# Phase A's output projection gathered to once per four batches, phase B's threshold tries moved up one tile, and a wider equality test

## The chip, the cores and the metric

One core of a Trainium2 chip runs the whole program as one launch. The metric is the device time of one execution in microseconds (us); the time given is the median of three executions. The profile is one further execution, recorded by the hardware profiler; its span runs from its first to its last instruction. Engines are named as in the profile: PE is TensorE's matmul, PEld its weight load, DVE is VectorE, ACT is ScalarE, POOL is GpSimd and SP is SyncE, which issues the DMAs here.

## The reference, cut to what matters

```python
x = x + xattn(layernorm(x), ctx, mask)   # phase A: 16 query heads on 4 key heads, RMS-normed q and k
x = x + ffn(layernorm(x))                # phase B
x = x + w8a8_xattn(layernorm(x), ...)    # phase C: quantised attention
x = x + mixed_factors(x)                 # phase C
...
# phase A, end:  out (100 tokens x 16 heads*128) @ Wo (2048 x 512)
...
# phase B:
z = x_flat @ ternary_quant(W_syn).T + b_syn          # 2048 hidden units
k = max(1, int(N * (1.0 - TARGET_SPARSITY)))          # 204
topv, _ = jax.lax.top_k(z, k)
thresh = topv[:, -1:]
hidden = jnp.where(z >= thresh, jax.nn.relu(z), 0.0)
out = hidden @ ternary_quant(W_out).T + b_out
return layernorm(x + out, gamma, beta)
```

x is 32 batches of 100 tokens by 512; ctx is 32 batches of 361 by 512. All is float32 at the edges. Each row of 2048 hidden values keeps its 204 largest.

## The kernel before, in words

Three phases run one after the other, each in a block of its own, and hand x over through the DRAM arrays `x1` and `x2`. Phase C is not touched.

**Phase A** (`phase_a`, L113) goes in groups of four batches (GB = 4), eight groups. `order_a` (L67) writes out by hand the order in which PE does its units; `step` (L558) issues one unit. A group begins with 16 query heads for its four batches together: a unit `q` is eight matmuls with 400 tokens moving (L588), `qss` sums squares (L596), ACT takes a root (L319), DVE a reciprocal (L470), POOL multiplies (L249). Then come four batches j of four steps i, one step for each key head: scores `S` (L633), softmax on DVE and ACT, four transposes `T` (L641), and the product with the values `PV` of the step before (L651), whose result DVE copies over the queries in `qo` (`evict_pv`, L474). Between these units PE prepares the keys and values of the next batch: context transposes `cT` (L568; evicted by ACT for even chunks, L260, and by DVE for odd ones, L406), then `K` (L606) and `V` (L622). In step i = 0 the unit `K(n, 0)` needs all four `cT` evicted.

The unit `out` (L654 to L662) is the output projection of one batch: for each of the 16 heads the batch's 100 tokens of `qo` are the weights and 512 columns of `wo` move, in two passes for float32, 32 instructions into the bank `av`. It stands in step i = 0 of the following batch, between the last `cT` and `K(n, 0)`; that of the fourth batch stands at the end of the group, behind the first two queries `qn` of the next group. DVE adds the result to a residual tile in `evict_out` (L481), and SP stores it to `x1` (L221), waits for that store, and loads the residual of the batch after next (L224). The residual tile has two slots of one batch.

**Phase B** (`phase_b`, L694) goes over 25 tiles t of 128 rows; z of two tiles is kept, in alternating slots. For a tile's threshold ACT runs a pass over 2048 columns (`evaluate`, L887) that counts how many z lie above a guess; DVE turns the count into the next guess (`next_try`, L1010 and L1011). There are six such passes, started by `first_try` (L1001, L1002). Then `extract` (L1013) masks z below the guess (L1018), takes the eight largest (L1020) and picks the threshold among them by the count (L1023). `verify` (ACT, L892) sums the sign of z minus the threshold; `check` (DVE, L1032) compares the sum with the one value 2*204 - 1 - 2048, PE sums the rows that differ (`count_bad`, L1206), and DVE loads that number into a register and branches: with any such row it runs a fall-back of 25 rounds of Max8 over the tile (L1038 to L1050). `hide` (L1060) makes the hidden layer of the tile before.

Each engine has its own hand-written order in `tile`: ACT L903, DVE L1098, PE L1214. In DVE's the tries of tile t stand between the work of its neighbours: `hide` and `check` of t - 1, `norm_first` (L968, L970) and `norm_rest` (L975 to L980) of t + 2, `evict_z` (L990, L993) of t + 1, and `residual`, `post_first` (L1071 to L1075) and `post_rest` (L1079, L1082) of t - 2. PE's order is `hidden_in` of t + 1 (32 matmuls, L1182), `count_bad` of t - 1 after the second quarter, transposes of the hidden layer (`hidden_turn`, L1192) and of x (`turn`, L1171, waits for L980), and `hidden_out` of t - 1 (32 matmuls, L1201), which waits until `post_first` of t - 2 has emptied its bank (L1071):

```python
def tile(t, k, prev, prev2, more_z, more_ln):      # PE, L1214
    ...
        hidden_in(t + 1, 0)
        hidden_in(t + 1, 1)
    if prev:
        count_bad(t - 1)
    ...
        hidden_out(t - 1)
```

## Time and profile before

| what | value |
|---|---|
| median of 3 executions | 4893.52 us (4891.33 to 4894.11) |
| the profiled execution's own time | 4893.51 us |
| its span | 4891.2 us |
| PE busy | 4415.5 us, 90% |
| DVE busy | 2835.3 us, 58% |
| ACT busy | 1947.4 us, 40% |
| phase A's last `out` ends | about 2638 us after the span's start |
| phase B's tiles | about 2719 to 3394 us |

Busy times count the union of an engine's instructions; matmuls are pipelined, so what one costs is the distance from its start to the next start, not its own length. In a row of a timeline the first number is the start in us from the span's beginning, the second the length, then the engine, the line, the operation, output and inputs, the count of merged instructions, and in brackets how long the engine had been idle before it and what ended that.

### The profile page before, as it was taken

The numbers are of one execution on the slowest core, as the hardware profiler recorded it, in microseconds if no ns is written. First come the engines' busy times: TensorE is split into PE (matmuls) and PEld (weight loads), VectorE is DVE, ScalarE is ACT, GpSimd is POOL, SyncE is SP. The second block draws the span as 40 slices with busy tenths as digits, with TensorE's granted clock in tenths as the row PEclk, the third lists the DMA queues.
The fourth block names the chain that finished last, engine by engine and source line by source line (L and its number), as shares of the span: only waits on it lengthen the run. The fifth ranks groups of instructions, "written<-read, shape, count | busy, mean of one in ns | idle before, by whom it ended". The sixth has DMA issues, their size and how long they took to land. (4 is left out here: it accounts for less than half of the span.)

```text
span 4891.2 us, 64408 instructions
## 1 busy us (share of the span) xinstructions
PE 4415.5 (90%) x19386; PEld 2369.9 (48%) x19386; DVE 2835.3 (58%) x6599; ACT 1947.4 (40%) x4308; POOL 485.5 (10%) x412
## 2 busy tenths in 40 slices
PE   7999999999999999999996789886899999999998
PEld 4554544445444454554553344443455555555554
DVE  6446445464464464644644788885466565656565
ACT  2333323333333233333333666663344444444444
POOL 1001001010010010100100111112200000000000
PEclk9999999999999999999997899998899999999999
DMA  3000000000000000000002000002211011100110
GB/s 120 17 20 11 26 20 17 19 11 17 20 10 26 20 17 12 18 17 20 10 13 96 11 32 32 26 32 75 91 32 30 25 31 31 32 27 27 31 32 9
DMA packets 73138, 141.85 MB, mean 29 GB/s; under 512 B 7450, under 2 KB 10750, under 8 KB 71765
## 3 DMA queue, kind: packets, MB, share of 16 engines
q1 hardware_dynamic: 72916, 139.19, 9.4%
q8 instruction: 104, 1.70, 0.2%
q14 instruction: 118, 0.96, 0.1%
HBM read 119.51 MB, written 19.66 MB: 28 GB/s over the span
## 5 line engine op out<-in xcount | busy, mean ns | idle before, releaser
L329 ACT ACTIVATE a_p<-a_p,a_low 100x361 f32<-100x361 f32 x512 | 301.9, 590 | 574.2 <-DVE a_low L491 573.6
L660 PE MATMUL a_av<-a_wo,a_qo 128*100 128x512 f32 x1024 | 448.5, 596 | 2.4 <-DVE a_qo L474 1.3
L588 PE MATMUL a_pj<-a_xT,a_wq 128*128 128x400 f32 x1024 | 368.7, 505 | 20.8 <-DVE a_qo L466 19.9
L633 PE MATMUL a_sc<-a_kn,a_qo 128*100 128x361 f32 x1024 | 367.2, 482 | 22.1 <-DVE a_low L491 22.1
L606 PE MATMUL a_pj<-a_wk,a_cT 128*121 128x512 f32 x768 | 361.5, 615 | 16.8 <-ACT a_cT L260 10.0
L887 ACT ACTIVATE b_sgn<-b_w_raw,b_nt 128x2048 bf16<-128x2048 f32 x150 | 300.0, 2000 | 182.7 <-DVE b_nt L1002 136.3
L1201 PE MATMUL b_o<-b_w_out,b_hT 128*128 128x512 f32 x800 | 351.6, 598 | 18.9 <-DVE b_y L1071 18.9
L1794 DVE CUSTOM_DVE_ANT_0 c_p<-c_sc,c_mask 100x361 f32<-100x361 f32 x512 | 251.2, 528 | 173.0 <-PE c_sc L1957 172.7
L1922 PE MATMUL c_pj<-c_cT,c_wkT 128*128 128x361 f32 x1024 | 340.7, 476 | 11.1 <-DVE c_cT L1691 6.4
L1925 PE MATMUL c_pj<-c_wvT,c_cT 128*121 128x512 f32 x768 | 346.5, 594 | 0.0
L622 PE MATMUL a_pj<-a_wv,a_cT 128*121 128x512 f32 x768 | 346.2, 594 | 0.0
L284 ACT COPY a_pT<-a_tb 121x300 f32<-121x300 f32 x256 | 102.1, 399 | 610.5 <-PE a_tb L641 610.5
L470 DVE RECIPROCAL a_rs<-a_rs 128x400 f32<-128x400 f32 x128 | 338.3, 2648 | 1.5 <-ACT a_rs L319 1.5
L1542 ACT ACTIVATE c_p<-c_p,c_low 100x361 f32<-100x361 f32 x512 | 302.6, 594 | 3.3 <-DVE c_low L1794 2.9
L660 PEld LDWEIGHTS a_av<-a_wo,a_qo 128*100 128x100 f32 x1024 | 169.5, 167 | 264.5 <-issue 254.1
L651 PE MATMUL a_av<-a_pT,a_v 121*128 121x400 f32 x768 | 283.6, 505 | 0.9 <-issue 0.6
L481 DVE TENSOR_TENSOR a_x_res<-a_av,a_x_res 100x512 f32<-100x512 f32 x32 | 22.1, 692 | 451.3 <-PE a_av L660 451.3
L588 PEld LDWEIGHTS a_pj<-a_xT,a_wq 128*128 128x128 f32 x1024 | 195.9, 192 | 174.5 <-DVE a_qo L466 24.4
L240 POOL TENSOR_TENSOR a_kb<-a_kb,a_k_ss 121x512 f32<-121x512 f32 x96 | 97.2, 1041 | 1771.6 <-DVE a_k_ss L424 1771.6
L641 PEld LDWEIGHTS a_tb<-a_ident,a_p 100*121 100x121 f32 x1536 | 204.6, 185 | 137.0 <-issue 89.2
L491 DVE CUSTOM_DVE_ANT_0 a_p<-a_sc,a_mask 100x361 f32<-100x361 f32 x512 | 253.7, 524 | 15.5 <-PE a_sc L633 9.7
L1966 PEld LDWEIGHTS c_tb<-c_ident,c_p 100*121 100x121 f32 x1536 | 193.2, 186 | 136.2 <-issue 69.9
(241 smaller groups left out, 6958.3 us busy)
## 6 DMA issues: line engine op xcount, KB each, us to landing
a_c_in<-in_ctx_dram SPq DMA_DIRECT2D x32, 484.0 KB
c_c_in<-in_ctx_dram SPq DMA_DIRECT2D x32, 484.0 KB
c_f_in<-in_L_ffn_factors_dram SPq DMA_DIRECT2D x8, 1024.0 KB, 5.4
a_c_in<-in_ctx_dram SPq DMA_DIRECT2D x32, 238.0 KB
c_c_in<-in_ctx_dram SPq DMA_DIRECT2D x32, 238.0 KB
a_x_in<-in_x_dram SPq DMA_DIRECT2D x8, 800.0 KB
a_x_res<-in_x_dram SPq DMA_DIRECT2D x32, 200.0 KB
x<-a_x_res SPq DMA_DIRECT2D x32, 200.0 KB
```

The lines of the kernel that those rows point to most:

```text
L329: nc.scalar.activation(p[:, r, 0:E], p[:, r, 0:E], ACT.Exp, bias=low[:, r:r + 1], scale=-1.0, accum_out=tot[:, r:r + 1]).then_inc(exp_set, 1)
L470: nc.vector.reciprocal(rs[:, (h - 1) % 2, :], rs[:, (h - 1) % 2, :]).then_inc(qr_set, 1)
L588: last = nc.tensor.matmul(pj_bank(part, u)[:, 0:GT], wq[:, c, h * HD:(h + 1) * HD], xT[:, c, :], start=c == 0, stop=c == DC - 1)
L606: last = nc.tensor.matmul(pj_bank(part, u)[0:EW, :], cT[:, c, e * EW:(e + 1) * EW], wk[:, c, :], start=c == 0, stop=c == DC - 1)
L622: last = nc.tensor.matmul(pj_bank(part, u)[0:EW, :], cT[:, c, i * EW:(i + 1) * EW], wv[:, c, :], start=c == 0, stop=c == DC - 1)
L633: nc.tensor.matmul(sc[r % 2][0:S, 0:E], qo[:, h, j * S:(j + 1) * S], kn[:, j % 2, i, :], start=True, stop=True).then_inc(s_full, 1)
L660: last = nc.tensor.matmul(av[0:S, :], qo[:, h, j * S:(j + 1) * S], wo[:, h, :], start=h == 0, stop=h == NH - 1)
L887: nc.scalar.activation(sgn[:], z[k], ACT.Sign, bias=nt[:, 0:1], accum_out=esum[:]).then_inc(e_set, 1)
L1201: mm = nc.tensor.matmul(ob[:], hT[:, m, :], w_out[:, m, :], start=m == 0, stop=m == NC_ - 1)
L1542: nc.scalar.activation(p[:, i % 2, r, 0:E], p[:, i % 2, r, 0:E], ACT.Exp, bias=low[:, i % 2, r:r + 1], scale=-1.0, accum_out=tot[:, k, h:h ...
L1922: last = nc.tensor.matmul(pj_bank(part, u)[:, 0:E], wkT[:, c, i * P:(i + 1) * P], cT[:, c, 0:E], start=c == 0, stop=c == DC - 1)
L1925: last = nc.tensor.matmul(pj_bank(part, u)[0:EW, :], cT[:, c, i * EW:(i + 1) * EW], wvT[:, c, :], start=c == 0, stop=c == DC - 1)
```

## The change

In phase A the unit `out` is gone from the batches. At the end of a group four units `oT` stand behind the last `PV`: `oT(c)` takes 128 columns of `wo` for each head as the weights and moves all 400 tokens of `qo`, into a bank of `pj`; DVE copies the result to `oT` (in the memory of `xn`), a unit `o(c)` transposes it back in four pieces into a bank of `tb`, and DVE adds that to a residual tile that now holds four batches. The first queries of the next group stand just before and just behind `o(3)`. SP stores four batches at once, waits for that store, and loads four residuals at once.

In phase B `extract` of tile t issues the first guess of tile t + 1 before its own mask pass, the second between mask and Max8, and the third after the threshold; `norm_first` moves ahead of `check`, `low_half` ahead of `extract`, and each remaining try stands one place later among the other work. On ACT `verify` of t - 1 stands behind the second pass in place of the first, and `ln_root` behind the third. `check` tests the sum against a range (two instructions into two columns, two matmuls on PE) so that a value equal to the threshold on either side does not lead to the fall-back.

```diff
                 todo += fill_b[i]
-            if i == 0 and j:
-                todo.append(("out", j - 1))
             if i == 0 and ahead:
...
             todo += [("T", j, i, 0), ("T", j, i, 1)]

...
     todo.append(("PV", GB - 1, KV - 1))
-    if part == 1:
-        todo += queries[1]
-    return todo + [("out", GB - 1)]
+    queries_first, queries_next = (queries[1][:1], queries[1][1:]) if part == 1 else ([], [])
+    todo += [("oT", 0), ("oT", 1), ("o", 0), ("oT", 2), ("o", 1), ("oT", 3), ("o", 2)]
+    return todo + queries_first + [("o", 3)] + queries_next
...
 def phase_a(nc, x, ctx, mask, Wq, bq, Wk, bk, Wv, bv, Wo, qn_w, kn_w, x1):

...
-        x_in, xn = sb("x_in", [S, GB, D]), sb("xn", [S, GB, D])
+        x_in, xn_oT = sb("x_in", [S, GB, D]), sb("xn_oT", [P, GB * D])
+        xn = xn_oT[0:S, :].rearrange("p (j d) -> p j d", j=GB)
+        oT = xn_oT[:, 0:DC * GT].rearrange("p (c s) -> p c s", c=DC)
         stats, mv, rstd = sb("stats", [S, GB, 6]), sb("mv", [S, GB, 2]), sb("rstd", [S, GB])
...
         qo = sb("qo", [P, NH, GT])

...
         pT = sb("pT", [EW, EN, HPK, S])
-        x_res = sb("x_res", [S, 2, D])
+        x_res = sb("x_res", [S, GB, D])
...
         kv_in, q_in, o_in, x_ld, made, const = sem("kv_in"), sem("q_in"), sem("o_in"), sem("x_ld"), sem("made"), sem("const")
-        c_ld, r_ld, r_st = ([sem(f"{n}{k}") for k in range(2)] for n in ("c_ld", "r_ld", "r_st"))
+        c_ld = [sem(f"c_ld{k}") for k in range(2)]
+        r_ld, r_st, res_set = sem("r_ld"), sem("r_st"), sem("res_set")
         passed = sem("passed")
...
         stats_set, mv_set, std_set, rstd_set, xn_set = (sem(n) for n in ("stats_set", "mv_set", "std_set", "rstd_set", "xn_set"))

...
         pick = lambda kinds: Numbers(*([u for u in o if kinds(u)] for o in orders))
-        in_tb = lambda b: (lambda u: u[0] in ("xTn", "cT", "kT", "T") and u[-1] % 2 == b)
+        in_tb = lambda b: (lambda u: u[0] in ("xTn", "cT", "kT", "T", "o") and u[-1] % 2 == b)
         tn = [pick(in_tb(0)), pick(in_tb(1))]
-        pjn = pick(lambda u: u[0] in ("qn", "q", "K", "V"))
+        pjn = pick(lambda u: u[0] in ("qn", "q", "K", "V", "oT"))
         scn = pick(lambda u: u[0] == "S")
-        avn = pick(lambda u: u[0] in ("PV", "out"))
+        avn = pick(lambda u: u[0] == "PV")
         pj_bank = lambda part, key: pj[(pjn.index[part][key] + (pjn.lead if part else 0)) % 2]
...
         LAST = NB // GB - 1

...
-            def load_residual(b, k):
-                sp.dma_start(x_res[:, k, :], x[bass.ds(b, 1), :, :].rearrange("o s d -> (o s) d")).then_inc(r_ld[k], 16)
+            def load_residual(g):
+                sp.dma_start(x_res[:], x[bass.ds(g * GB, GB)].rearrange("b s d -> s b d")).then_inc(r_ld, 16)
...
             load_context(0, 0)

...
                         sp.dma_start(dst, src).then_inc(loaded, 16)
-            load_residual(0, 0)
-            load_residual(1, 1)
             load_context(1, 1)
+            load_residual(0)
...
                 for j in range(GB):

...
                         sp.dma_start(x_in[:], x[bass.ds(g * GB + GB, GB)].rearrange("b s d -> s b d")).then_inc(x_ld, 16)
-                    sp.wait_ge(av_free, avn.at(part, g, ("out", j)) + 2)
-                    sp.dma_start(x1[bass.ds(b, 1), :, :].rearrange("o s d -> (o s) d"), x_res[:, k, :]).then_inc(r_st[k], 16)
-                    sp.wait_ge(r_st[k], (g * 2 + j // 2 + 1) * 16)
-                    if part == 1 or j < GB - 2:
-                        load_residual(b + 2, k)
+                sp.wait_ge(res_set, (g + 1) * DC)
+                sp.dma_start(x1[bass.ds(g * GB, GB)].rearrange("b s d -> s b d"), x_res[:]).then_inc(r_st, 16)
+                sp.wait_ge(r_st, (g + 1) * 16)
+                if part == 1:
+                    load_residual(g + 1)
...

...
-                def evict_out(j):
-
-                    dve.wait_ge(av_full, avn.at(part, g, ("out", j)) + 1)
-                    dve.wait_ge(r_ld[j % 2], (g * 2 + j // 2 + 1) * 16)
-                    nc.vector.tensor_tensor(x_res[:, j % 2, :], av[0:S, :], x_res[:, j % 2, :],
-                                            ALU.add).then_inc(av_free, 1)
+                def evict_out(c):
+                    key = ("oT", c)
+                    dve.wait_ge(pj_full, pjn.at(part, g, key) + 1)
+                    nc.vector.tensor_copy(oT[:, c, :], pj_bank(part, key)[:, 0:GT]).then_inc(pj_free, 1)
+
+                def add_out(c):
+
+                    b = c % 2
+                    if c == 0:
+                        dve.wait_ge(r_ld, (g + 1) * 16)
+                    dve.wait_ge(t_full[b], tn[b].at(part, g, ("o", c)) + 1)
+                    at = x_res[:, :, c * P:(c + 1) * P]
+                    nc.vector.tensor_tensor(at, tb[b][0:S, :].rearrange("p (j d) -> p j d", j=GB), at, ALU.add).then_inc(t_free[b], 1)
+                    dve.wait_ge(t_free[b], tn[b].at(part, g, ("o", c)) + 1)
+                    dve.sem_inc(res_set, 1)
...
                     ahead = part == 1 or j < GB - 1

...
                         normalise(i, 1)
-                        if i == 0 and j:
-                            evict_out(j - 1)
                         if i == 0 and ahead:
...
                         evict_probs(part, g, j, i, 1)

...
                 evict_pv(GB - 1, KV - 1)
-                evict_out(GB - 1)
+                evict_out(0)
+                for c in range(1, DC):
+                    evict_out(c)
+                    add_out(c - 1)
+                add_out(DC - 1)
...

...
                     last.then_inc(av_full, 1)
-                elif kind == "out":
-                    _, j = u
-                    if part == 1 and j == 0:
+                elif kind == "oT":
+                    _, c = u
+                    if part == 1 and c == 0:
                         pe.wait_ge(o_in, 16 * O_LOADS)
-                    pe.wait_ge(av_free, avn.at(part, g, u) + 1)
+                    pe.wait_ge(pj_free, pjn.at(part, g, u) + 1)
                     for h in range(NH):
-                        last = nc.tensor.matmul(av[0:S, :], qo[:, h, j * S:(j + 1) * S], wo[:, h, :], start=h == 0,
+                        if c == 0 and h == NH - HPK:
+                            pe.wait_ge(av_free, avn.at(part, g, ("PV", GB - 1, KV - 1)) + 2)
+                        last = nc.tensor.matmul(pj_bank(part, u)[:, 0:GT], wo[:, h, c * P:(c + 1) * P], qo[:, h, :], start=h == 0,
                                                 stop=h == NH - 1)
-                    last.then_inc(av_full, 1)
+                    last.then_inc(pj_full, 1)
+                elif kind == "o":
+                    _, c = u
+                    b = c % 2
+                    pe.wait_ge(pj_free, pjn.at(part, g, ("oT", c)) + 3)
+                    pe.wait_ge(t_free[b], tn[b].at(part, g, u))
+                    for j in range(GB):
+                        last = nc.tensor.transpose(tb[b][0:S, j * P:(j + 1) * P], oT[:, c, j * S:(j + 1) * S], ident[:])
+                    last.then_inc(t_full[b], 1)
...
                 step(0, 0, u)

...
         below, top, pick8, idx, thr, cut, bad = (sb("below", [P, N]), sb("top", [P, WINDOW]), sb("pick8", [P, WINDOW]), sb("idx", [P, 1]),
-                                                 sb("thr", [P, 1]), sb("cut", [P, 1]), sb("bad", [P, 1]))
+                                                 sb("thr", [P, 1]), sb("cut", [P, 1]), sb("bad", [P, 2]))
         flag = sb("flag", [1, 1], mybir.dt.int32)
...
         h, hT = sb("h", [P, N]), sb("hT", [P, NC_, P])

...
                 evaluate(t, k, 0)
+                evaluate(t, k, 1)
                 if prev:
                     verify(t - 1, 1 - k)
-                evaluate(t, k, 1)
+                evaluate(t, k, 2)
                 if more_ln:
                     ln_root(t + 2)
-                evaluate(t, k, 2)
                 if prev:
...
                     evict_hidden(t - 1, 1)

...
-            def extract(t, k):
+            def extract(t, k, more_z):
...
                 link(nc.vector.tensor_scalar(cut[:], nt[:], -1.0, None, ALU.mult))
+                link(nc.vector.tensor_scalar(idx[:], esum[:], -0.5, TOPK - N / 2, ALU.mult, ALU.add), wait=False)
+                if more_z:
+                    first_try(t + 1)
                 link(nc.vector.scalar_tensor_tensor(below[:], z[k], cut[:], z[k], ALU.is_lt, ALU.mult), wait=False)
-                hold(dve, thr_a, t * 4 + 2, passed)
+                if more_z:
+                    next_try(t + 1, 0)
+                hold(dve, thr_a, t * 4 + 3, passed)
                 link(nc.vector.max(top[:], below[:]), wait=False)
-                nc.vector.tensor_scalar(idx[:], esum[:], -0.5, TOPK - N / 2, ALU.mult, ALU.add).then_inc(thr_a, 1)
                 dve.wait_ge(thr_a, t * 4 + 4)
...
                 nc.vector.tensor_scalar(cut[:], thr[:], 0.0, None, ALU.max).then_inc(flag_set, 1)
+                if more_z:
+                    next_try(t + 1, 1)
...
                 dve.wait_ge(v_set, t + 1)
-                nc.vector.tensor_scalar(bad[:], vsum[:], float(2 * TOPK - 1 - N), None, ALU.not_equal).then_inc(bad_set, 1)
+                nc.vector.tensor_scalar(bad[:, 0:1], vsum[:], float(2 * TOPK - 2 - N), None, ALU.is_lt).then_inc(bad_set, 1)
+                nc.vector.tensor_scalar(bad[:, 1:2], vsum[:], float(2 * TOPK - N), None, ALU.is_gt).then_inc(bad_set, 1)
                 dve.wait_ge(bad_full, t + 1)
...
                 hold(dve, flag_set, t * 3 + 3, passed)

...
                     hide(t - 1, 1 - k)
-                next_try(t, 0)
+                if more_ln:
+                    norm_first(t + 2)
                 if prev:
                     check(t - 1, 1 - k)
-                if more_ln:
-                    norm_first(t + 2)
-                next_try(t, 1)
                 if more_z:
                     evict_z(t + 1, 1 - k, 0)
+                next_try(t, 2)
                 if prev2:
...
                     norm_rest(t + 2)
-                next_try(t, 2)
                 if more_z:
                     evict_z(t + 1, 1 - k, 1)
+                next_try(t, 3)
                 if prev2:
                     post_first(t - 2)
-                next_try(t, 3)
                 if more_z:
                     evict_z(t + 1, 1 - k, 2)
+                next_try(t, 4)
                 if prev2:
                     post_rest(t - 2)
-                next_try(t, 4)
                 if more_z:
                     evict_z(t + 1, 1 - k, 3)
-                extract(t, k)
-                if more_z:
-                    first_try(t + 1)
                 if more_ln:
                     low_half(t + 2)
+                extract(t, k, more_z)
...
             first_try(0)
+            next_try(0, 0)
+            next_try(0, 1)
             tiles(dve, tile)
...
             residual(TILES - 2)

...
             def count_bad(t):
-                pe.wait_ge(bad_set, t + 1)
-                nc.tensor.matmul(tb[0][0:1, 0:1], bad[:], ones[:, 0:1], start=True, stop=True).then_inc(bad_full, 1)
+                pe.wait_ge(bad_set, 2 * t + 2)
+                nc.tensor.matmul(tb[0][0:1, 0:1], bad[:, 0:1], ones[:, 0:1], start=True, stop=False)
+                nc.tensor.matmul(tb[0][0:1, 0:1], bad[:, 1:2], ones[:, 0:1], start=False, stop=True).then_inc(bad_full, 1)
...
             for n in range(ZB):

```

## Rows read from the trace of the kernel before

**Rows 1.** Stages: phases A and B; length, then busy PE, PEld, DVE, ACT, POOL, clock, DMA.

```profile
0.00:2640.00 2640.00, 2456.85 (x8064) 1293.72 (x8064) 1383.67 (x3037) 824.40 (x1909) 230.40 (x231) 0.98 0.07 21
...
2720.00:3400.00 680.00, 589.77 (x2109) 283.50 (x2107) 526.19 (x1102) 429.43 (x545) 127.72 (x103) 0.97 0.08 28
```

**Rows 2.** PE in order of time, batch 1 of the third group.

```profile
820.22 13.98 PE L660 MATMUL a_av<-a_wo,a_qo 128*100 128x512 f32 x32
834.03 3.60 PE L606 MATMUL a_pj<-a_wk,a_cT 128*121 128x512 f32 x8
```

**Rows 3.** Stretches, columns as in rows 1: a seam, batch 0, a whole batch.

```profile
1038.90:1041.00 2.10, 2.09 (x3) 1.18 (x4) 2.10 (x2) 0.00 (x0) 0.00 (x0) 0.50 0.42 110
...
769.20:772.00 2.80, 2.79 (x4) 1.21 (x5) 0.49 (x2) 0.00 (x0) 0.00 (x0) 0.50 0.00 0
...
812.30:875.80 63.50, 61.04 (x210) 31.76 (x209) 28.44 (x85) 19.49 (x51) 3.04 (x3) 1.00 0.11 32
```

**Rows 4.** PE in order of time, from one group into the next.

```profile
1038.91 4.49 PE L588 MATMUL a_pj<-a_xT,a_wq 128*128 128x400 f32 x8 [3.09 <-DVE a_qo L466]
...
1043.91 2.85 PE L588 MATMUL a_pj<-a_xT,a_wq 128*128 128x400 f32 x8
1046.60 0.83 PE L596 MATMUL a_ssb<-a_sq,a_ones 128*128 128x400 f32 x2
```

**Rows 5.** PE in order of time, one tile of phase B.

```profile
3006.99 0.19 PE L1206 MATMUL b_t<-b_ones,b_bad 128*1 128x1 f32 x2
...
3013.48 0.65 PE L1171 MATMUL b_x<-b_ident,b_xn 128*128 128x128 f32 x4 [1.86 <-DVE b_xn L980]
3013.97 1.04 PE L1192 MATMUL b_t<-b_ident,b_h 128*128 128x128 f32 x8
3015.83 11.43 PE L1201 MATMUL b_o<-b_w_out,b_hT 128*128 128x512 f32 x26 [0.83 <-DVE b_y L1071]
```

**Rows 6.** DVE in order of time, batch 1 of the third group.

```profile
820.21 0.54 DVE L406 COPY a_cT<-a_tb 128x363 f32<-128x363 f32 x1
```

**Rows 7.** DVE in order of time, the same tile of phase B.

```profile
3006.41 0.15 DVE L1032 TENSOR_SCALAR b_bad<-b_vsum 128x1 f32<-128x1 f32 x1 [0.97 <-ACT b_sgn_v L892]
...
3008.64 0.69 DVE L968 BATCH_NORM_STATS2 b_stats<-b_x_in 128x6 f32<-128x512 f32 x1 [1.28 <-issue]
...
3009.58 0.12 DVE L1010 TENSOR_SCALAR b_off<-b_esum 128x1 f32<-128x1 f32 x1
...
3015.04 0.73 DVE L1071 SCALAR_TENSOR_TENSOR b_y<-b_o,b_scale,b_xr 128x512 f32<-128x512 f32 x1
...
3016.87 0.12 DVE L1010 TENSOR_SCALAR b_off<-b_esum 128x1 f32<-128x1 f32 x1
...
3019.52 0.15 DVE L1010 TENSOR_SCALAR b_off<-b_esum 128x1 f32<-128x1 f32 x1 [0.24 <-ACT b_sgn L887]
3019.71 0.93 DVE L1011 SCALAR_TENSOR_TENSOR b_nt<-b_off,b_step_w,b_nt 128x1 f32<-128x1 f32 x1
```

**Rows 8.** PE in order of time, batch 0 of the third group.

```profile
769.21 5.26 PE L606 MATMUL a_pj<-a_wk,a_cT 128*121 128x512 f32 x8 [1.24 <-ACT a_cT L260]
```

**Rows 9.** The reciprocals' line: counts, then ns min/median/max, first and last start.

```profile
L470 DVE RECIPROCAL a_rs<-a_rs x128: 2594/2653/2655, 59.9 to 2399.1; 128x400 f32<-128x400 f32 x128
```

**Rows 10.** PE in order of time, the end of phase A.

```profile
2622.23 15.75 PE L660 MATMUL a_av<-a_wo,a_qo 128*100 128x512 f32 x32 [0.67 <-DVE a_qo L474]
```

**Rows 11.** DMA issues by size, with median us to landing.

```profile
x<-b_yo SPq DMA_DIRECT2D x25, 256.0 KB, 2.1
...
b_w_raw<-in_L_ffn_W_out_dram SPq DMA_DIRECT2D x4, 1024.0 KB, 5.2
```

**Rows 12.** ACT in order of time, the first pass of a tile in phase B.

```profile
3002.30 2.00 ACT L887 ACTIVATE b_sgn<-b_w_raw,b_nt 128x2048 bf16<-128x2048 f32 x1 [5.66 <-DVE b_nt L1002]
```

**Rows 13.** The Max8 passes' line, columns as in rows 9.

```profile
L1020 DVE MAX8 b_top<-b_below x25: 2294/2295/2296, 2737.3 to 3362.7; 128x8 f32<-128x2048 f32 x25
```

**Rows 14.** PE in order of time, batch 3 of the third group.

```profile
947.16 1.47 PE L568 MATMUL a_tb<-a_ident,a_c_in 121*128 121x121 f32 x6 [6.20 <-ACT a_pT L284]
```

## The prediction, made before the changed kernel ran

> **What bounds the kernel now.** I read the busy times by stage first. Phase A is 2457 of 2640 us PE and half DVE; phase B's 680 us are 590 PE, 526 DVE and 429 ACT [rows 1]. One engine sets the pace of A, a ring of three that of B. So a change in A is priced in PE's starts, and one in B along whichever ring of waits closes last. Then I read PE in order of time. A unit `out` takes 13.81 us from its start to that of the `K` behind it (820.22 to 834.03) [rows 2]; there are 32, 24 within a group and eight at the ends. A whole batch with one takes 63.5 us, in which DVE is busy 28.4 [rows 3]: without `out` about 50 are left, still far above DVE's need, so PE keeps the pace.
>
> **Phase A, removed.** Per group four `out`, 4 x 13.81 = 55.2 us, and what stands behind the fourth: 3.09 us in which PE waits for the bank of the first query, which DVE frees only after it has added that `out`, and 4.49 - 2.85 = 1.64 us because the next eight matmuls start at a granted clock of 0.50, the lower level of 1.2 GHz [rows 3, 4]. Together 60.0.
>
> **Phase A, added.** `oT` has as many instructions as `out` had, 32 for each of four chunks, but 400 columns move and not 512. The nearest row is the queries' matmul of the same shape: eight in 2.69 us (1043.91 to 1046.60) [rows 4], 0.336 each; 128 x 0.336 = 43.0. The four `o` are 16 transposes. Four of phase B's go in 0.49 (3013.48 to 3013.97) and are 0.65 long [rows 5]; so 2.0 to 2.6, and I take 2.0, since a start-to-start time is what a queue of them costs. DVE's four copies of `oT` and four adds are each like the 0.54 of [rows 6] or the 0.73 of [rows 7], 5 us in all, beside PE's 45; without that cover they would cost those 5. The thirteenth head of `oT(0)` waits for the last `PV` copy behind 24 matmuls, 8 us: covered.
>
> What loses its cover is `K(n, 0)`. It needs the last context eviction, which ends on DVE at 820.21 + 0.54 = 820.75 [rows 6], 0.53 after `out` could start, plus a handover of 0.06 (y ends on DVE at 3015.77, PE starts at 3015.83) [rows 5, 7]. I take 0.6 for each of three `K` per group, 23 in all, as the last batch prepares no successor. Bounds: 0, and 2.9 from batch 0, which has no `out` there today: 1.24 of waiting and 5.26 in place of 3.60 [rows 2, 8]. I take the near end: these very rows show when the eviction ends, and batch 0 has other waits ahead.
>
> At the seam `oT(3)`, `o(2)`, `qn(0)`, `o(3)`, `qn(1)` follow one another, and DVE's last add lies beside `qn(1)`, so the 3.09 and the 1.64 go. Late next is DVE's first reciprocal: ACT's root now comes behind `qn(1)` and no longer beside `out`, and the query stage runs at the pace of the reciprocals. No row shows by how much; bounds 0 and one reciprocal, 2.65 [rows 9]; I take the middle, 1.3.
>
> SP now waits for the fourth add, stores 800 KB, waits for that, loads 800 KB; queued behind is the next group's first context, needed a query stage and a batch later. Nothing waits for it. On ACT and POOL nothing of A is moved past other work.
>
> Per group 60.0 - (43.0 + 2.0 + 1.8 + 1.3) = 11.9, seven times: 83. In the last group the last `out` runs slow, 15.75 behind 0.67 of idle [rows 10]: removed 41.4 + 16.4 = 57.8; added 43.0 + 2.0 + 1.9 for the same slow start + 1.2 for two `K` + the tail. The tail is one more copy with its handovers, 1.0, and a store of 800 KB in place of 200: 256 KB land in 2.1 us and 1024 KB (a load) in 5.2 [rows 11], so 600 KB more are 2.4. Net 57.8 - 51.5 = 6. **Phase A: -89 us.**
>
> **Phase B.** ACT idles 5.66 us before a tile's first pass, waiting for the first guess [rows 12]. Filling that looks worth 25 x 5.66 = 140 us, but ACT isn't in the ring that closes last. That ring is: PE counts the bad rows (3006.99), DVE reads the number, branches and works down its list to y (done 3015.77), PE starts `hidden_out` (3015.83), then two quarters of `hidden_in`, then counts again [rows 5, 7]. On PE's leg nothing is changed. On DVE's leg two tries stand before and after; only `norm_first` leaves it, 3008.64 to 3009.58 = 0.94 [rows 7]. The second test's matmul adds 0.1 (two of one column are 0.19 long [rows 5]); its DVE instruction lies beside PE. So 0.84 for each of the 21 tiles with all neighbours: 18. The last tile is a bare chain of passes, two of them now done ahead while `hide` and `verify` move into it: I count one pass, 2.0 [rows 12]. **Phase B: -20.**
>
> DVE's own ring is the check on this. It loses its wait for `verify`, 0.97, since that pass ends under `hide` and `norm_first`. But the fifth guess (3019.52) waits for a pass that stands on ACT behind `y_root`, which waits for `post_first` (3015.04 to 3016.87); today DVE spends `post_rest` beside that pass, and afterwards it doesn't, so the 0.24 grows to about 1.1. The 0.93 of the instruction behind it [rows 7] may stay or shrink to the 0.2 of its like. Net -0.1 to -0.8 per tile. If the slow 0.93 hits a second guess, it is +0.6. Bounds for B: a loss of 15, and a gain of 25 x 2.7 = 67, PE's own waits per tile (1.86 + 0.83 [rows 5]), if all went.
>
> **The equality test.** 25 Max8 for 25 tiles [rows 13]: a fall-back would add 26, so none ran, and accepting equal values removes nothing here. Gain 0.
>
> **The sum.** 4893.5 (the profiled execution's own time, 2.3 above its span and equal to the median) - 89 - 20 = 4784.
>
> **A rule weighed.** Behind 3.09 us without work PE's clock is granted at 0.50 [rows 3, 4]; behind 1.86 us in phase B four transposes still go in 0.49 [rows 5]. By these, waits of 0.6 at `K` leave the 2.4 GHz alone, and the sum stays 4784. The Trainium skill ("TensorE: Matmul & The Clock Gate", section "A second HAM failure mode: psum-queue depth-cycling") says that frequent small idles between groups of matmuls can make the clock fall and rise over and over, which speaks against taking the filler out. By that rule the sum would be rival 1's.
>
> **Rivals.**
> 1. The waits at `K` bring the low clock each time. Price: 5.26 - 3.60 = 1.66, x 23 = 38: 4822. For it: batch 0's `K` stands at 0.50 behind a wait of 1.24 [rows 3, 8]. Against: that batch has more idle ahead. 12%.
> 2. DVE's ring closes phase B, -2 in place of -20: 4802. For it: the rings are within 0.7 us of each other. 18%.
> 3. PE's waits in phase B vanish: -67 in place of -20: 4737. Against: `turn` still waits for x behind the flag. 6%.
> 4. Slower. Place: each of the 23 `K`. Today DVE and ACT use `out` to catch up; without it the wait could be of the kind at 947.16, 6.20 us behind DVE's backlog [rows 14], with 1.66 of slow clock after it: 7.9 x 23 = 181 in place of 14, so 4784 + 167 = 4951. It decides from (109 + 14) / 23 = 5.3 us a `K` on. Against: DVE needs 28.4 us in a batch of 50 [rows 3], and the backlog at 947 is the layer norm's, once a group. 5%.
> 5. The change doesn't do all it says: the seam keeps its stall, because DVE's list there is longer by eight instructions, 7 x 4.7 = 33: 4817. (The wider test as the real source is excluded by [rows 13].) 7%.
>
> **How the numbers follow.** The forecast keeps 52%, within 4770 to 4800 by its own bounds (transposes 5, reciprocal 9, some of `K` 10). Rivals 1, 2 and 5 carry the range up to 4824, the unknown part of phase B's gain down to 4760; outside are rivals 3 and 4 and the far ends, about 2 in 10. About 0.2% (10 us) is what a measurement of this kernel can tell from no change. Every case but rival 4 is faster by more; 2 in 100 are for several misses together: faster 0.93, same 0.02, slower 0.05.
>
> **What would show it.** Right: L660 gone and its successor near 344 us busy for 1024 matmuls of 400 columns; phase A shorter by some 89; `K` waiting about 0.6; the first query behind the seam without its 3.09; phase B's Max8 nearer together by 0.8 than now, (3362.7 - 2737.3) / 24 = 26.06 [rows 13]; ACT's 5.66 gone; the test's row without the 0.97. Wrong: `K` rows of 5 us (rival 1), a wait well over 1.1 at the fifth guess (rival 2), or a granted clock in phase A under the 0.98 of [rows 1].

## The result, and the profile after

The changed kernel takes 4958.15 us (median of 4, 4957.07 to 4959.33) against 4893.82 us of the kernel before beside it (4 runs, 4891.33 to 4898.04): a ratio of 1.0132, interval 1.0117 to 1.0147. It is 64 us slower, where the forecast was 109 us faster. The profiled execution took 4958.11 us, its span is 4955.1 us against 4891.2.

Three rows of the page: busy time per engine, then the 40 slices for PE and its granted clock.

```profile
PE 4347.5 (88%) x19564; PEld 2414.1 (49%) x19564; DVE 2958.0 (60%) x6735; ACT 1957.7 (40%) x4308; POOL 484.0 (10%) x412
...
PE   7999999999999999999985908998699999999998
...
PEclk9999999999999999999996959999899999999999
```

PE does less than before (4347.5 against 4415.5 us) and the kernel is longer: PE waits more. The slices show where: one slice behind phase A's end in which PE is at 0. By stage, with the columns of [rows 1]:

```profile
0.00:2594.00 2594.00, 2387.31 (x8192) 1336.90 (x8192) 1398.61 (x3069) 823.71 (x1909) 230.05 (x231) 0.97 0.07 22
2673.00:3464.00 791.00, 595.67 (x2160) 287.05 (x2158) 631.81 (x1204) 441.20 (x545) 125.78 (x99) 0.89 0.07 23
...
2851.60:2984.40 132.80, 0.80 (x4) 0.18 (x2) 122.24 (x79) 0.00 (x0) 0.00 (x0) 0.52 0.00 0
```

The third row is the answer to the sign: for 132.8 us DVE alone works; ACT and POOL stand still, and PE but for 0.80 us. DVE in order of time says what it does there:

```profile
2850.60 0.14 DVE L1062 CAST b_flag<-b_t 1x1 int32<-1x1 f32 x1 [0.96 <-PE b_t L1233]
2851.61 1.23 DVE L1066 COPY b_below<-b_w_raw 128x2048 f32<-128x2048 f32 x1 [0.86 <-DVE b_flag L1062]
2853.00 2.29 DVE L1069 MAX8 b_top<-b_below 128x8 f32<-128x2048 f32 x1 [0.16 <-issue]
...
2982.08 2.35 DVE L1078 SCALAR_TENSOR_TENSOR b_h<-b_w_raw,b_cut 128x2048 f32<-128x2048 f32 x1
```

This is the fall-back: the flag comes from PE, the branch is taken, and 25 rounds of Max8 and replacement follow. It ran for one tile; before, for none [rows 13].

The balance, from the first instruction of each phase: phase A ends (DVE's first instruction of phase B) at 2595.14 us instead of 2641.79, 46.7 earlier. Phase B, from there to DVE's first instruction of phase C, takes 870.8 us instead of 757.3, 113.5 more; without the 132.8 it would be 19.3 shorter. Phase C differs by 3 us. Together -46.7 + 113.5 - 3 = +64. So two things were left to explain: why the fall-back ran, and why phase A gave 47 and not 89.

For the second, PE at the same seam as [rows 4], now behind the last `o`:

```profile
1015.06 0.60 PE L682 MATMUL a_tb<-a_ident,a_xn_oT 128*100 128x128 f32 x4
1015.49 2.85 PE L599 MATMUL a_pj<-a_xT,a_wq 128*128 128x400 f32 x8
1018.18 0.83 PE L607 MATMUL a_ssb<-a_sq,a_ones 128*128 128x400 f32 x2
1020.31 2.95 PE L599 MATMUL a_pj<-a_xT,a_wq 128*128 128x400 f32 x8 [1.29 <-DVE a_qo L466]
1026.54 0.91 PE L607 MATMUL a_ssb<-a_sq,a_ones 128*128 128x400 f32 x2 [3.27 <-ACT a_rs L319]
1027.29 4.54 PE L599 MATMUL a_pj<-a_xT,a_wq 128*128 128x400 f32 x8
1031.66 0.83 PE L607 MATMUL a_ssb<-a_sq,a_ones 128*128 128x400 f32 x2
```

PE's 3.09 before the query has become 1.29, and a wait of 3.27 for ACT's root has come behind it; the next eight matmuls are again slow, at a granted clock of 0.67. ACT at that moment:

```profile
1018.38 0.59 ACT L294 ACTIVATE a_sq<-a_pj,a_bq 128x400 f32<-128x400 f32 x1 [2.53 <-PE a_pj L599]
1024.50 1.28 ACT L319 ACT_TABLE_LOAD   x1 [5.53 <-issue]
```

And DVE:

```profile
1019.56 1.29 DVE L466 TENSOR_SCALAR a_qo<-a_pj,a_bq,a_qw 128x400 f32<-128x400 f32 x2 [3.18 <-ACT a_sq L294]
```

Between its square, which is the last instruction of the loop's body, and the table load, which is the first of the next pass, ACT is idle for 5.53 us, and "issue" says that it waited for nothing the profile shows. The profile puts DVE's idle time down to ACT's square, which had ended at 1018.97; but this line, too, is the first of its loop's body. So the suspicion: the way back from the end of the loop to its start.

From one square sum (L607) to the next PE needs 3.36 us where nothing stands in the way. The first eight distances behind a seam say what it costs beyond 8 x 3.36. Phase A has seven seams: at six of them ACT and DVE go back to the start of the loop, at the seventh they leave it. Before: 3.4, 5.1, 4.9, 3.6, 4.9, 3.5 and, at the seventh seam, 1.0, together 26.4 us. After: 6.8, 7.9, 6.8, 7.9, 6.7, 7.9 and 0.0, together 44.0 us.

### The profile page after: what moved, and what is told of

It reads as the page before. It is cut to its first block and busy times, and to the rows that moved or that the text cites. A ratio compares the mean times of both kernels' runs of the same rounds, so it can differ in the third digit from the quotient of the medians.

```text
span 4955.1 us, 64735 instructions
## 1 busy us (share of the span) xinstructions
PE 4347.5 (88%) x19564; PEld 2414.1 (49%) x19564; DVE 2958.0 (60%) x6735; ACT 1957.7 (40%) x4308; POOL 484.0 (10%) x412
## 5 line engine op out<-in xcount | busy, mean ns | idle before, releaser
L617 PE MATMUL a_pj<-a_wk,a_cT 128*121 128x512 f32 x768 | 352.9, 603 | 33.3 <-DVE a_cT L406 17.0
L673 PE MATMUL a_pj<-a_qo,a_wo 128*128 128x400 f32 x1024 | 348.4, 500 | 0.0
L294 ACT ACTIVATE a_sq<-a_pj,a_bq 128x400 f32<-128x400 f32 x128 | 76.0, 594 | 606.5 <-PE a_pj L599 606.5
L673 PEld LDWEIGHTS a_pj<-a_qo,a_wo 128*128 128x128 f32 x1024 | 193.7, 190 | 145.3 <-issue 1.2
L1993 PE MATMUL c_tb<-c_ident,c_p 100*121 100x100 f32 x1536 | 223.5, 278 | 34.5 <-DVE c_cT L1718 25.7
L1227 PEld LDWEIGHTS b_o<-b_w_out,b_hT 128*128 128x128 f32 x800 | 150.8, 191 | 205.8 <-issue 180.7
```

The costliest lines, as they stand in the source:

```text
L617: last = nc.tensor.matmul(pj_bank(part, u)[0:EW, :], cT[:, c, e * EW:(e + 1) * EW], wk[:, c, :], start=c == 0, stop=c == DC - 1)
L673: last = nc.tensor.matmul(pj_bank(part, u)[:, 0:GT], wo[:, h, c * P:(c + 1) * P], qo[:, h, :], start=h == 0, stop=h == NH - 1)
L1227: mm = nc.tensor.matmul(ob[:], hT[:, m, :], w_out[:, m, :], start=m == 0, stop=m == NC_ - 1)
L1993: last = nc.tensor.transpose(tb[t][0:EW, e * S:(e + 1) * S], p[:, half_p, r, e * EW:(e + 1) * EW], ident[0:S, 0:S])
```

## The experiments

Theories on the fall-back. T1: the new projection adds up the 16 heads in another form, x1 comes out different in its last bits, and with it a row that the search doesn't settle. As to how, T1a: the last guess equals one of the row's own z. Such a value counts as neither above nor below (sign 0), the count is a half, the index matches none of the ranks 1 to 8, the threshold is picked as zero, and the row counts as bad. T1b: any other way in which the search misses that row. T2: the search's new order of tries causes it. For phase A, T3: the loop's way back on ACT and DVE, ACT's of which `out` covered. T4: DVE's longer list at the seam.

**Each half of the change alone.** The changed phase A with phase B as before:

> Phase A of the changed kernel with phase B of the one before. Theory T1 (bits): the projection in its new form adds in another order and changes the last bits of x1; one row then ends its search badly, whatever phase B's order and test. T1 expects the fall-back in one tile here too: 25 + 1 Max8 passes of it, some 133 us; 4893.8 - 47 (phase A as measured) + 133 = 4980. Theory T2 (search): the moved tries or the wider test of phase B call it. T2 expects no fall-back: 4893.8 - 47 = 4847.

And phase A as before with the changed phase B:

> Phase A of the kernel before with phase B of the changed one. T1 (bits) expects no fall-back and phase B's gain alone: 4893.8 - 20 = 4874, Max8 passes some 25.2 us apart. T2 (search) expects the fall-back: 4893.8 - 20 + 133 = 5007.

Measured: the first 4980.05 us (4975.98 to 4981.26), ratio 1.0178 (1.0161 to 1.0195); the second 4869.19 (4862.03 to 4874.26), ratio 0.9949 (0.9931 to 0.9966). The fall-back goes with the projection. DVE's groups of the first run:

```profile
L1041 DVE MAX8 b_top<-b_below 128x8 f32<-128x2048 f32 x25 | 57.4, 2295 | 3.8 <-DVE b_below L1039 3.1
L1062 DVE MAX8 b_top<-b_below 128x8 f32<-128x2048 f32 x25 | 57.4, 2295 | 8.3 <-issue 8.3
```

L1062 is the fall-back, with the search and the test of before around it; in the second run that line has no record. T2 falls.

**The branch not taken.** The change, with the fall-back left out:

```diff
-                with dve.If(rows > 0):
+                with dve.If(rows > P):
```

> The changed kernel, but the branch asks for more bad rows than a tile has, so the fall-back is left out and the tile in question keeps what its search gave. Both theories expect the fall-back's whole price to go, 133 us from its copy at 2851.6 to its last pass at 2984.4: 4958 - 133 = 4825. If the time stays above 4860, something else in phase B was slowed as well.

Measured: 4821.79 us (4814.69 to 4823.45), ratio 0.985 (0.9833 to 0.9866). The fall-back's price is 136 us between the runs.

**Is it a half count?** The count's index is rounded to a whole number before it is compared with the ranks; everything else as in the change:

```diff
-                link(nc.vector.tensor_scalar(idx[:], esum[:], -0.5, TOPK - N / 2, ALU.mult, ALU.add), wait=False)
+                link(nc.vector.tensor_scalar(idx[:], esum[:], -0.5, TOPK - N / 2 - 0.25, ALU.mult, ALU.add), wait=False)
...
+                link(nc.vector.tensor_scalar(idx[:], idx[:], MAGIC, None, ALU.add), wait=False)
...
-                nc.vector.memset(rank8[:, n:n + 1], n + 1.0)
+                nc.vector.memset(rank8[:, n:n + 1], MAGIC + n + 1.0)
```

> The changed kernel, but the rank looked for among the eight largest is the count rounded down to a whole number (a quarter taken off, then a large number added, in one more small instruction on DVE per tile; the ranks carry the same large number). T1a (half count): the bad row's last guess equals one of its own values, whose sign is 0 and counts a half, so its rank matches none of 1 to 8. Expects no fall-back and 4825 to 4828. T1b: the row's count ends outside the eight ranks, or more than two of its values are equal at the threshold. Expects the fall-back to stay: 4958 to 4961.

Measured: 4827.58 us (4827.35 to 4827.96), ratio 0.9865 (0.9849 to 0.9882), and no record in the fall-back's line. A count off by a half is the only thing that this edit mends.

**How many rows?** The change, with the branch taken only for more than one bad row (`rows > 1`); a single bad row is left without its fall-back:

> The changed kernel with the branch taken only when more than one row of a tile fails the test; a single failing row is left as it is. If it is one row whose guess equals one of its own values, so that its count is a half: the branch is not run and the time is that of the kernel without it, 4821 to 4825 us. If a tile has several failing rows (a search that went wrong at large, or a stale count): 4958 us, as the change.

Measured: 4823.90 us (4822.28 to 4825.29), ratio 0.9867 (0.9852 to 0.9882). One row of 3200 cost some 130 us.

**Is it the data's last bits?** The same projection with its 16 heads added in the reverse order:

```diff
-                        last = nc.tensor.matmul(pj_bank(part, u)[:, 0:GT], wo[:, h, c * P:(c + 1) * P], qo[:, h, :], start=h == 0,
+                        last = nc.tensor.matmul(pj_bank(part, u)[:, 0:GT], wo[:, NH - 1 - h, c * P:(c + 1) * P], qo[:, NH - 1 - h, :], start=h == 0,
```

> The changed kernel with the sixteen heads of each projection unit added in the reverse order, the same instructions otherwise (the wait for the last value product comes before the first head instead of the thirteenth, under 1 us per group). T1 (bits) expects x1's last bits to fall another way: most likely no row with a half count, no fall-back and 4825 to 4832; a second draw of the lottery could hit again, at 4960. If the fall-back were a property of the projection's form and not of the bits, it stays in the same tile at 4960.

Measured (two runs): 4829.05 us (4828.18 to 4829.92), ratio 0.9874 (0.9854 to 0.9894), without the fall-back. The same sums in another order of adding escape it: whether it runs is a matter of rounding. That x1 differs from before in nothing but its last bits was not read out; the runs fit it, and show directly the half count and the single row.

**The loop's way back.** The change without the fall-back, and phase A's seven passes through the loop written out one behind the other on ACT and DVE, so that there is nothing to go back to:

```diff
-            with eng.Fori(0, LAST) as g:
-                body(1, g)
+            for g in range(LAST):
+                body(1, g)
```

> The kernel of e3 (changed, fall-back left out) with the seven passes of phase A's group loop written out on ACT and DVE, so that these two have no way back; PE, POOL and SP keep their loops, and no other instruction changes. Theory T3 (loop): the waits at the seam, 1.29 and 3.27 us and the slow matmuls behind, are ACT's and DVE's way from the loop's last instruction to its first, which the last unit out used to cover. Expects them gone, some 6 us at each of 7 seams: 4822 - 42 = 4780. Theory T4 (list): they are the longer list of work there, copies, adds and the late root. Expects 4822, unchanged.

The same edit on the kernel before:

> The kernel before with the same two loops written out. T3 expects its 3.09 us at the seam and the 1.64 of slow matmuls to go too: 4893 - 7 x 4.7 = 4860. T4, by which PE waits there because DVE first has to add the last unit out, expects 4893.

And with ACT alone written out:

> The kernel of e6 with only ACT's loop written out. T3 expects the wait for the root (3.27 us) and the slow matmuls behind it (1.7) to go and the wait for DVE (1.29) to stay or grow to some 3, as in the kernel before: 4822 - 7 x 3.5 = 4797, between e3 and e6. T4 expects 4822.

Measured: 4792.73 us (4790.59 to 4793.61), ratio 0.9798 (0.9782 to 0.9815); the kernel before 4867.60 (4867.17 to 4870.70), ratio 0.9955 (0.9938 to 0.9972); ACT alone 4791.75 (4788.11 to 4795.26), ratio 0.98 (0.9784 to 0.9817). Against the change without the fall-back T3 gives 29 to 30 us back (27, if each run is set against the kernel before beside it; 28.9 and 27.2 by the end of phase A); T4 would have given nothing. Behind the seven seams the 41.3 us of the change without the fall-back become 0 with both written out and 9.8 with ACT alone: it is mostly ACT's way back that counts in the changed kernel. That the kernel gains 29 and not 41, nor the 42 expected, is for the most part the clock. The `K` in the first batch of a group went at the low level in two of the eight groups without the fall-back, and in all eight with both loops written out. Here in the same group, at a granted clock of 1.00:

```profile
1083.99 3.69 PE L617 MATMUL a_pj<-a_wk,a_cT 128*121 128x512 f32 x8 [0.96 <-ACT a_cT L260]
```

And with both loops written out, at 0.67:

```profile
1067.49 5.33 PE L621 MATMUL a_pj<-a_wk,a_cT 128*121 128x512 f32 x8 [1.32 <-ACT a_cT L264]
```

In the kernel before 26.4 become 6.8, with all seven seams alike at 1.0; the rest of the 23 us that this run gains on the kernel before beside it (4890.52) is not assigned. ACT's groups of the three kernels from 400 to 2500 us, which leaves out the first seam, the idle time before the first table load of a pass last; the kernel before:

```profile
L319 ACT ACT_TABLE_LOAD x6 | 7.7, 1283 | 14.8 <-issue 14.8
```

The changed kernel:

```profile
L319 ACT ACT_TABLE_LOAD x6 | 7.7, 1283 | 27.5 <-issue 27.5
```

The change with ACT written out:

```profile
L323 ACT ACT_TABLE_LOAD x6 | 7.7, 1283 | 0.1
```

Five of the six starts are ways back; the sixth follows the last pass of the loop, which goes on to the code behind it. So a way back is 14.8 / 5 = 3.0 us before and 27.5 / 5 = 5.5 after (at the first seam 2.9 and 5.6), and written out it is nothing. With ACT written out PE's seam reads:

```profile
1011.44 0.83 PE L611 MATMUL a_ssb<-a_sq,a_ones 128*128 128x400 f32 x2
1013.63 2.95 PE L603 MATMUL a_pj<-a_xT,a_wq 128*128 128x400 f32 x8 [1.35 <-DVE a_qo L470]
1016.42 0.83 PE L611 MATMUL a_ssb<-a_sq,a_ones 128*128 128x400 f32 x2
1017.10 2.85 PE L603 MATMUL a_pj<-a_xT,a_wq 128*128 128x400 f32 x8
1019.78 0.83 PE L611 MATMUL a_ssb<-a_sq,a_ones 128*128 128x400 f32 x2
```

From one square sum to the next it is 4.98 and 3.36 us, where the change had 8.36 (1018.18 to 1026.54) and 5.12 (to 1031.66). The 1.35 in front of the query is DVE's way back and is still there; the clock stays up.

**Why 5.5 and not 3.0?** Nothing in ACT's own list explains it. But at the seam SP now stores 800 KB. DMA packets by queue, the changed kernel from 1018 to 1025 us (packets, MB, share of the 16 engines):

```profile
q1 hardware_dynamic: 412, 0.82, 41.7%
q14 instruction: 3, 0.02, 1.3%
q8 instruction: 1, 0.02, 0.9%
```

Instruction packets are under way while the way back is open, and they share the DMA engines with the store and the load behind it. In the kernel before the same stretch (1020 to 1026 us) has three instruction packets and nothing else. And in the changed kernel the packets start late. ACT's last instruction ends at 1018.97, and from 1019 to 1021.5 us only the store's packets start:

```profile
q1 hardware_dynamic: 252, 0.51, 58.8%
```

From there to 1023 us, where the store runs out:

```profile
q1 hardware_dynamic: 27, 0.04, 8.1%
q14 instruction: 3, 0.02, 5.9%
```

The first of these three starts 2.6 us behind ACT's last instruction, in the kernel before 0.7, and the table load starts 1.5 us behind the end of the last one ahead of it in both. So the store was held back, in the change without the fall-back and with its loops kept:

```diff
                 sp.wait_ge(res_set, (g + 1) * DC)
+                if part == 1:
+                    sp.wait_ge(qr_set, g * NH + (NH + 6))
                 sp.dma_start(x1[bass.ds(g * GB, GB)].rearrange("b s d -> s b d"), x_res[:]).then_inc(r_st, 16)
```

> The changed kernel without the branch's body (it is never taken), and with SyncE's store of 800 KB held back until the sixth reciprocal of the next group, some 25 us behind the seam; everything else as in the run without the branch (4821.8 us). Open: ScalarE's way back to the loop's start takes 5.5 us at five seams of the change, where it took 2.9 to 3.1 before, and the store's packets (over 200 GB/s, where before 200 KB went) run in the same microseconds. If the store is what lengthens it: ScalarE's idle time ahead of its table load falls to about 3 us and the seam by 2.4 us, and by up to 1.7 more where the clock then stays up, five times: 4802 to 4810 us. If the store has nothing to do with it: 5.5 us stays and the time is 4822 us, within 5.

Measured: 4794.35 us (4794.16 to 4795.21), ratio 0.9803 (0.9789 to 0.9816): 27 us less than with the store at the seam (25 against the kernel before beside each, 24.7 by the end of phase A), and more than the 12 to 20 expected. ACT's group, then PE at the seam:

```profile
L321 ACT ACT_TABLE_LOAD x6 | 7.7, 1283 | 14.9 <-issue 14.9
```

```profile
1010.49 0.83 PE L609 MATMUL a_ssb<-a_sq,a_ones 128*128 128x400 f32 x2
1012.74 2.95 PE L601 MATMUL a_pj<-a_xT,a_wq 128*128 128x400 f32 x8 [1.42 <-DVE a_qo L468]
1016.26 0.91 PE L609 MATMUL a_ssb<-a_sq,a_ones 128*128 128x400 f32 x2 [0.56 <-ACT a_rs L321]
1017.00 2.85 PE L601 MATMUL a_pj<-a_xT,a_wq 128*128 128x400 f32 x8
1019.69 0.83 PE L609 MATMUL a_ssb<-a_sq,a_ones 128*128 128x400 f32 x2
```

The way back is 3.0 us again, PE's wait for the root 0.56 instead of 3.27, and with that short wait the clock doesn't fall. Behind the seven seams 41.3 us become 14.9: of the 26.4 gained, 2.6 at each of six seams are the wait (8.38 to 5.77 here), and the rest is the clock, which had fallen at five of the six (second distances of 5.13 to 6.34, against 3.43 now) and at two of them cost more than the 1.7 of the one seam that the expectation was worked out from. The edit also moves the loads behind the store, so it shows that these transfers do it, not which of the two.

**Everything together.** The count rounded, and both loops written out; and the same with ACT's alone:

> The changed kernel with its whole computation, the guess's count rounded to a whole number, and phase A's passes written out on ScalarE and VectorE instead of looped. If the two causes add, as the runs so far say: 4792.7 (branch never taken, both loops written out) plus 5.8 (what the rounding instruction cost, 4827.6 against 4821.8) = 4798 us, no record of the branch's Max8. If the longer instruction streams cost something of their own, or the rounding only hid the branch by luck, above 4827.

> As the run with both loops written out, but VectorE keeps its loop. VectorE's way back is still to be seen at the seam (PE idle by 1.4 us before a query, 6 seams, 8 us) but the run without the branch showed no difference in the time (4791.8 against 4792.7). Expected 4797.6 to 4806 us; 4806 if VectorE's 8 us come out, 4798 if something gives them back.

Measured: 4793.98 us (4787.46 to 4795.39), ratio 0.9803 (0.979 to 0.9816), and 4800.01 (4795.89 to 4800.47), ratio 0.9816 (0.9802 to 0.9829). The first leaves nothing of the reference out and beats the kernel before by 95 us and the changed one by some 160. DVE's way back is worth the 6 us between these two, yet it was worth nothing between the two runs without the fall-back (4792.73 and 4791.75); what it costs beside ACT's stays open within that. The rounded count with the later store and the loops kept was not run; by the sums it would be about 4794.4 + 5.8 = 4800 us, an estimate.

## Why the prediction was wrong, point by point

**The equality test: the step that turned the sign.** The prediction read from [rows 13] that no fall-back ran, and put "Gain 0" on it. That is right for the kernel before and says nothing about the kernel after: the branch depends on the data, and the change feeds it other last bits. It weighed the test's edit only for what it would remove, and called a wider test as the source of a difference excluded by the same row. What was missing was a price for a branch that doesn't run today: 25 rounds at 2.3 + 2.3 us plus what leads in and out, with everything else standing still, 133 us, more than the whole forecast gain. The wider test accepts a tie at the threshold that was picked, but the accident lies one step ahead, where no threshold is picked at all.

**The seam: the step that cost phase A half of its gain.** The 3.09 us were put down to DVE adding the last `out`, and counted as gone with it, together with 1.64 of slow clock. Most of them were DVE's way back to the loop's start. The trace of before says so in two places that the prediction did not use. One is DVE's row at the same place:

```profile
1038.16 1.29 DVE L466 TENSOR_SCALAR a_qo<-a_pj,a_bq,a_qw 128x400 f32<-128x400 f32 x2 [2.28 <-issue]
```

Its idle time ends in "issue", not in a wait. The other is the seventh seam, where the loop is left: the same `out` and the same add stand in front of it, and the wait is 0.71. PE at the fourth and the seventh seam of the kernel before:

```profile
1368.18 2.95 PE L588 MATMUL a_pj<-a_xT,a_wq 128*128 128x400 f32 x8 [3.34 <-DVE a_qo L466]
...
2348.57 2.95 PE L588 MATMUL a_pj<-a_xT,a_wq 128*128 128x400 f32 x8 [0.71 <-DVE a_qo L466]
```

These rows also show that the slow clock followed at only some of the seams (2.95 here, 4.49 in [rows 4]). So the removal was over-counted, 7 x 4.73 = 33.1 us where the seams cost 26.4, and the added term was too small, 7 x 1.3 = 9.1 us where they cost 44.0. That is 6.7 + 34.9 = 41.6 us, as much as the 89 - 47 = 42 us missing; the runs that take the way back away, or the store from beside it, gave 25 to 30 of it. Other terms moved by up to 9 us, counted between PE's starts, and nearly cancel: the `K` of a group's first batch went at the low clock in six of the eight groups before and in one after, 9 us gained; the last `PV` units of a group went at it more often (3.44 us to the next unit's start at a granted clock of 0.58, where 2.02 is usual), 6 us lost; `K` waits 3 more (below). Nor does phase A, unchanged, always take the same time: it ends at 2641.8 us in the kernel before and at 2637.0 in the run that changes phase B alone. What is late next was named correctly (ACT's root), its size was not, because ACT's way back lay beside `out` and the larger transfer at the seam was costed only for SP: "Nothing waits for it".

**The sizes that held.** The new projection, and `K`, from the page's groups, then the `K` behind its wait:

```profile
L617 PE MATMUL a_pj<-a_wk,a_cT 128*121 128x512 f32 x768 | 352.9, 603 | 33.3 <-DVE a_cT L406 17.0
...
L673 PE MATMUL a_pj<-a_qo,a_wo 128*128 128x400 f32 x1024 | 348.4, 500 | 0.0
```

```profile
812.70 3.69 PE L617 MATMUL a_pj<-a_wk,a_cT 128*121 128x512 f32 x8 [0.81 <-DVE a_cT L406]
...
818.68 3.62 PE L617 MATMUL a_pj<-a_wk,a_cT 128*121 128x512 f32 x8
```

348.4 us against 344. `K` waits 33.3 us in all where it was 16.8, 16.5 more against 13.8 forecast; the 23 new waits are 0.8 each where 0.6 was taken. Rival 1 did not come: behind 0.81 us of waiting the eight matmuls take 3.69, as without a wait 3.62, and at none of the 23 do they take more. The rule of the Trainium skill ("TensorE: Matmul & The Clock Gate", section "A second HAM failure mode: psum-queue depth-cycling"), that frequent small idles between groups of matmuls can make the clock fall and rise over and over, which the page tells of another kernel in bf16, is not borne out by these waits. At the seam, where two waits of 1.29 and 3.27 follow each other, the clock did fall, to 0.67 over the stretch behind, and with 1.42 and 0.56 it did not; but without the fall-back the first seam has waits of 1.36 and 3.32, and it stayed at 1.00. Of the signs of being wrong one did show: phase A's granted clock is 0.97, under the 0.98 of [rows 1], and the places are the seams and the last `PV`, not these `K`. Rival 4 did not come either.

**Phase B.** Without the fall-back's 132.8 us phase B is 19.3 us shorter, where 20 were forecast; the runs in which the fall-back doesn't run have 20 to 27. The Max8 row and three of DVE's in order of time:

```profile
L1046 DVE MAX8 b_top<-b_below x25: 2286/2291/2296, 2691.0 to 3429.5; 128x8 f32<-128x2048 f32 x25
```

```profile
3109.11 0.12 DVE L1059 TENSOR_SCALAR b_bad<-b_vsum 128x1 f32<-128x1 f32 x1
...
3110.66 0.14 DVE L1062 CAST b_flag<-b_t 1x1 int32<-1x1 f32 x1 [1.37 <-PE b_t L1233]
...
3121.89 0.15 DVE L1031 TENSOR_SCALAR b_off<-b_esum 128x1 f32<-128x1 f32 x1 [0.94 <-ACT b_sgn L908]
```

(3429.5 - 2691.0 - 132.8) / 24 = 25.24 us a tile against 26.06, so 0.82 where 0.84 were worked out. The test's wait of 0.97 [rows 7] is gone, and the fifth guess waits 0.94 where "about 1.1" was expected; the ring through the flag (1.37 of waiting for PE) closes last. Rival 2 did not come, nor rival 3.

**Rival 5** had the seam's place, and its time, 4817, is near the 4822 of the change without the fall-back; its mechanism, a longer list on DVE, is not what the runs showed. No rival had the fall-back; the slower one sat at `K`.

## What to carry to other kernels

Before a data-dependent branch is costed at nothing because it doesn't run, write down what it costs once, and ask whether the change alters the bits that decide it: a new order of adding is enough. In a kernel with hardware loops look at the first instruction of the body on each engine for idle time that ends in "issue", compare with the pass in which the loop is left, and name the work that lies beside it; whoever removes that work uncovers it. And ask of a larger transfer not only who waits for its end, but what else is fetched while it runs.

## What the runs showed of the hardware

A loop's way back cost ACT 2.8 to 3.1 us, and 5.5 us while 800 KB were stored and loaded again, at up to some 270 GB/s; with the same store held back by some 25 us it was 3.0, and with the loop written out 0.1 for all seams together. What lay beside it decided what that cost: under `out` ACT's way back cost nothing; without `out` a seam cost five to eight us beside the store and 2.4 to 2.7 with the store held back, DVE's way back and the clock included. The Trainium skill ("Runtime: NRT & Kernel Launch", section "Instruction fetch mechanics") says that a taken branch to code outside the window that is held makes the engine fetch its page by DMA before it goes on, and "DMA: Bandwidth & Descriptors" (section "Queues, rings and completion order") that each DMA engine takes turns between its queues, a packet at a time. The traces fit both: packets of one instruction queue in the way back looked at (two before, three after, three with the store later), which start later beside the store, and a longer way back there. Whose instructions these packets carry, and which packet waited behind which, no trace here shows.

One value equal to a guess in one row of 3200 was enough to keep every engine but DVE idle for 133 us.
